# A graph network on one core: in the last layer, 24 of 277 edge blocks take their node rows from one-hot matrix products instead of gathers

## The diff under test

Every 11th block from block 20 on (20, 31, ... 273: 24 blocks, `FETCHED`) is taken out of GpSimd's list. Its 384 node rows come from TensorE: for each of the 49 node tiles VectorE compares the block's 384 source indices, held as integers in every partition (`source_row`), with the tile's 128 node numbers, one per partition (`source_col`), which gives a 128x384 one-hot matrix (`source_hot`). TensorE multiplies it by that tile of the table. The table is needed in SBUF for this, as two float32r terms (the float32 with its 12 low bits cleared, and the rest): `last_halves`. The 98 products of a fetched block add up in bank7, a float32 product adds the edge features' part, ScalarE copies the sum to SBUF (`turned_pre`), TensorE turns it by three transposes into the bank in which `edge_products` would have put its result, and VectorE copies it where `add_features` would have added.

The work for one fetched block is spread over the 11 blocks that end six blocks before it: `portion(i)` names four or five node tiles for each of the blocks 4 to 267, so that 8 or 10 of the products stand in nearly every block of the layer. Twelve one-hot matrices can be in flight (`NHOT`). In the first 13 blocks the table comes back from HBM chunk by chunk and is split (`load_last_rows`, `last_parts`, `last_high_half`). `node_share` moves from bank7 to bank2.

```diff
+FETCH_EVERY, FETCH_FROM, COPY_AFTER, FETCH_LAG = 11, 4, 12, 16
+FETCHED = [FETCH_FROM + FETCH_LAG + FETCH_EVERY * k for k in range(NFETCH)]
+GATHERED = [n for n in range(NB) if n not in FETCHED]
+NHOT = 12
+def portion(i):
+    k, j = divmod(i - FETCH_FROM, FETCH_EVERY)
+    if i < FETCH_FROM or k >= NFETCH:
+        return []
+    return [(k, h) for h in range(NTILE * j // FETCH_EVERY, NTILE * (j + 1) // FETCH_EVERY)]
...
 @@ sync engine, last layer
+                    for c in range(2):
+                        load_last_rows(c)
+                    for k in range(2):
+                        load_sources(k)
...
 @@ gpsimd
+                if l == 3:
+                    nc.gpsimd.iota(source_col_i[:, :], pattern=[[P, NTILE]], base=0, channel_multiplier=1).then_inc(const_built, 1)
-                for n in range(BLOCKS[l]):
+                for n in range(BLOCKS[l]) if l < 3 else GATHERED:
...
-                        after(pool, pre_ready, n - LAPS + 1)
+                        ordinal = GATHERED.index(n)
+                        if ordinal >= LAPS:
+                            pool.wait_ge(pre_ready, GATHERED[ordinal - LAPS] + 1)
...
 @@ scalar, block n
+                        if n < NCH:
+                            last_high_half(n)
+                        for k in fetch_starting(n - COPY_AFTER):
+                            act.wait_ge(fetch_summed, k + 1)
+                            after(act, edge_mm, FETCHED[k - 1] + 1 if k > 0 else 0)
+                            nc.scalar.copy(turned_pre[:, :], bank[7][:, 0:BT * P]).then_inc(fetch_copied, 1)
...
 @@ tensor
+                if n in FETCHED:
+                    pe.wait_ge(fetch_copied, FETCHED.index(n) + 1)
+                    for j in range(BT):
+                        mm = nc.tensor.transpose(edge_bank(n)[:, j * D:(j + 1) * D], turned_pre[:, j * P:(j + 1) * P], ident[:, :])
...
+            def fetch_portion(i):
+                for k, h in portion(i):
...
+                    y = hot_number(k, h)
+                    pe.wait_ge(source_hot_ready, y + 1)
+                    for a in range(2):
+                        mm = nc.tensor.matmul(bank[7][:, 0:BT * P], last_halves[:, h, a, :], source_hot[:, y % NHOT, :],
+                                              start=(h == 0 and a == 0), stop=False)
+                    mm.then_inc(source_hot_used, 1)
+                    if h == NTILE - 1:
+                        nc.tensor.matmul(bank[7][:, 0:BT * P], mw[:, 1, :], efT[:, n // 2 % NEF, n % 2 * BT * P:(n % 2 + 1) * BT * P],
+                                         start=False, stop=True).then_inc(fetch_summed, 1)
...
                             node_share(n - 1)
+                        fetch_portion(n - 1)
                         pe.wait_ge(msg_ready, n + 1)
                         sum_block(3, n)
...
 @@ vector
+                    if n in FETCHED:
+                        after(dve, block_summed, BLOCKS_BEFORE[3] + n - NMSG + 1)
+                        nc.vector.tensor_copy(msg[:, n % NMSG].rearrange("p t d -> p (t d)"), edge_bank(n)[:, 0:BT * D]).then_inc(pre_ready, 1)
+                        return
...
+                def source_hots(i):
+                    for k, h in portion(i):
...
+                        after(dve, source_hot_used, y - NHOT + 1)
+                        nc.vector.tensor_scalar(source_hot[:, y % NHOT, :], source_row[:, k % 2], source_col[:, h:h + 1], None,
+                                                ALU.is_equal).then_inc(source_hot_ready, 1)
...
                             add(n - ADD_LAG)
+                        if n < NCH:
+                            last_parts(n)
+                        source_hots(n)
```

More of the change, by code:

```diff
@@ L165, with fetch_starting, hot_number @@
 EARLY_REST = 128
+FETCH_EVERY, FETCH_FROM, COPY_AFTER, FETCH_LAG = 11, 4, 12, 16
+NFETCH = (NB - 1 - FETCH_FROM - FETCH_LAG) // FETCH_EVERY + 1
+FETCHED = [FETCH_FROM + FETCH_LAG + FETCH_EVERY * k for k in range(NFETCH)]
+GATHERED = [n for n in range(NB) if n not in FETCHED]
+NHOT = 12
+assert FETCHED[-1] < NB and COPY_AFTER >= FETCH_EVERY + 1 and FETCH_LAG >= COPY_AFTER + AHEAD + 1
+def portion(i):
[3 more added lines that the diff above has]
+    return [(k, h) for h in range(NTILE * j // FETCH_EVERY, NTILE * (j + 1) // FETCH_EVERY)]
+def fetch_starting(i):
+    return [k for k in range(NFETCH) if FETCH_FROM + FETCH_EVERY * k == i]
+def hot_number(k, h):
+    return NTILE * k + h
 DIRECT = 2
@@ L236, in staggered, with gnn_kernel @@
                 stage(c, c % 2, JC if c < NCH - 1 else JL)
-def gnn_kernel(nc, x, src_t, dst_t, dst_first, tile_first, edge_T, WlT, bl, WrT, mw1, mb1, uw1, ub1, uw2, ub2, out):
+def gnn_kernel(nc, x, src_t, src_row, dst_t, dst_first, tile_first, edge_T, WlT, bl, WrT, mw1, mb1, uw1, ub1, uw2, ub2, out):
     with ExitStack() as ctx:
@@ L374, in gnn_kernel @@
         hot_left_h = hot_left.bitcast(BF16).rearrange("p (n h) -> p n h", h=2)
+        last_rows_in = [sem(f"last_rows_in{q}") for q in range(2)]
+        source_row_in = [sem(f"source_row_in{q}") for q in range(2)]
+        source_hot_ready = sem("source_hot_ready")
+        source_hot_used = sem("source_hot_used")
+        fetch_summed = sem("fetch_summed")
+        fetch_copied = sem("fetch_copied")
         consts_in = sem("consts_in")
@@ L601, in left_edges, with load_last_rows, load_sources @@
                     sp.wait_ge(s["added"], NCH * NT + 1)
+            def load_last_rows(c):
+                n = JC if c < NCH - 1 else JL
+                after(sp, st[2]["half1_ready"], NCH + c - 1 if c > 1 else 0)
+                sp.dma_start(xin[:, c % 2, 0:n], node_rows(table[3], c, n)).then_inc(last_rows_in[c % 2], 16)
+            def load_sources(k):
+                n = FETCHED[k]
+                after(sp, source_hot_ready, NTILE * (k - 1))
+                sp.dma_start(source_row[:, k % 2], src_row[0:1, n * BT * P:(n + 1) * BT * P].to_broadcast([P, BT * P])
+                             ).then_inc(source_row_in[k % 2], 16)
             def write_out(c):
@@ L635, in _ @@
                         load_edges(h)
+                        for c in (at + 2, at + 3):
+                            if c < NCH:
+                                load_last_rows(c)
+                        for n in (at, at + 1):
+                            for k in fetch_starting(n + 8):
+                                if k >= 2:
+                                    load_sources(k)
                         for n in (at, at + 1):
@@ L1093, in node_share @@
                 after(pe, st[4]["z_ready"], c)
-                nc.tensor.matmul(bank[7][:, 0:n * P], uw[:, 0, :], hT[:, cols(c, n)], start=True, stop=True).then_inc(st[4]["z_mm"], 1)
+                nc.tensor.matmul(bank[2][:, 0:n * P], uw[:, 0, :], hT[:, cols(c, n)], start=True, stop=True).then_inc(st[4]["z_mm"], 1)
             def chunk_convolve(k):
@@ L1555, in add_features, with last_parts @@
                                             gath[:, BT * place:BT * (place + 1), :].rearrange("p t d -> p (t d)"), ALU.add).then_inc(pre_ready, 1)
+                def last_parts(c):
+                    n = JC if c < NCH - 1 else JL
+                    if c == 0:
+                        dve.wait_ge(st[3]["hn_turned"], NCH)
+                    dve.wait_ge(last_rows_in[c % 2], 16 * (c // 2) + 16)
+                    after(dve, st[2]["half0_ready"], NCH + c - 1 if c > 1 else 0)
+                    nc.vector.tensor_scalar(hn[:, c % 2, 0:n].bitcast(I32), xin[:, c % 2, 0:n].bitcast(I32), -(1 << LOW_BITS), None,
+                                            ALU.bitwise_and).then_inc(st[2]["high_ready"], 1)
+                    dve.wait_ge(st[2]["high_ready"], NCH + c + 1)
+                    nc.vector.tensor_tensor(last_halves[:, c * JC:c * JC + n, 1, :], xin[:, c % 2, 0:n], hn[:, c % 2, 0:n],
+                                            ALU.subtract).then_inc(st[2]["half1_ready"], 1)
+                def source_hots(i):
+                    for k, h in portion(i):
+                        if k == 0 and h == 0:
+                            dve.wait_ge(const_built, 6)
+                            step(nc.vector.tensor_copy(source_col[:, :], source_col_i[:, :]))
+                            for q in range(2):
+                                dve.wait_ge(table_in[3][q], 16 * -(-(NCH - q) // 2))
+                        if h == 0:
+                            dve.wait_ge(source_row_in[k % 2], 16 * (k // 2) + 16)
+                        y = hot_number(k, h)
+                        after(dve, source_hot_used, y - NHOT + 1)
+                        nc.vector.tensor_scalar(source_hot[:, y % NHOT, :], source_row[:, k % 2], source_col[:, h:h + 1], None,
+                                                ALU.is_equal).then_inc(source_hot_ready, 1)
                 if l == 2:
```

43 lines of the change are left out of this document (34 added, 9 removed).

## The program it belongs to

```
h = relu(layernorm(x))
msg_in = concat([h[src], edge_features], axis=1)        # 106250 x 256
messages = silu(msg_in @ mw1 + mb1)                     # 106250 x 128
aggregated = segment_sum(messages, dst, num_segments=N) # 6250 x 128
upd_in = concat([h, aggregated], axis=1)
updated = silu(upd_in @ uw1 + ub1) @ uw2 + ub2
x = x + h + updated
```

## The kernel as it stood

| | |
|---|---|
| median of 3 runs | 2480.08 us (2478.36 to 2483.4) |
| the profiled execution, its own time | 2479.29 us |
| its span in the trace | 2477.5 us |
| busy over the span: PE, DVE, ACT, POOL | 81%, 44%, 45%, 76% |
| the last layer's gathers | 831, issued from 1425.3 to 2462.8 us |

### One profiled run, no edit

How to read it: one execution, slowest core, us unless ns; L and a number is a source line. 1 busy time by engine, 2 the same in 40 slices (tenths; PEclk the granted TensorE clock), 3 DMA queues, 4 the chain that set the end, 5 groups by cost and what they waited for, 6 DMA issues and landing times.

```text
span 2477.5 us, 39166 instructions
## 1 busy us (share of the span) xinstructions
PE 1996.9 (81%) x10734; PEld 1522.4 (61%) x10734; DVE 1079.1 (44%) x3131; ACT 1108.0 (45%) x2015; POOL 1884.2 (76%) x2550
## 2 busy tenths in 40 slices
PE   1599998888799889899999777777787778877776
PEld 0244544444377777587778557677776677766765
DVE  8877877776533323634444422222222222222222
ACT  4776766665487767587677421111111111111111
POOL 4488888888488888588888077777777777777775
PEclk9789999999999999999999885555555555555555
DMA  4388988787577778487778333343333333334332
GB/s 122 112 307 278 308 281 272 265 284 244 204 243 245 243 220 254 133 273 232 230 244 264 120 109 103 109 109 110 108 109 108 111 108 108 109 106 112 108 104 55
DMA packets 262388, 443.69 MB, mean 179 GB/s; under 512 B 34708, under 2 KB 211031, under 8 KB 255511
## 3 DMA queue, kind: packets, MB, share of 16 engines
q1 hardware_dynamic: 196744, 259.07, 34.5%
q0 software_dynamic: 58224, 119.35, 16.9%
q10 hardware_dynamic: 7200, 62.72, 6.4%
HBM read 360.58 MB, written 80.42 MB: 178 GB/s over the span
## 4 chain that ended last, share of the span: by engine, by line
POOL 59%; issue 16%; PE 15%; DVE 6%; ACT 2%; DMA 2%; DVEq 1%; POOLq 0%; ACTq 0%
POOL gath L772 53%; PE bank L1056 7%; POOL early_rest L778 5%; PE bank L1006 2%; DMA gath<-table,src_sb 1%; PE bank L1086 1%; PE bank L1064 1%; DMA table<-shared 0%; PE bank L1101 0%; ACT shared L898 0%; PE bank L1238 0%; DVE acc L1714 0%; ACT unit L517 0%; PE bank L1102 0%; PE bank L1239 0%
## 5 line engine op out<-in xcount | busy, mean ns | idle before, releaser
L772 POOL DMA_INDIRECT gath<-table,src_sb x1644 | 1599.5, 973 | 447.7 <-issue 441.3
L1006 PE MATMUL bank<-onehot,msg 128*128 128x31 f32 x1662 | 383.1, 384 | 249.7 <-DVE onehot L1460 173.3
L1006 PEld LDWEIGHTS bank<-onehot,msg 128*128 128x128 f32 x1662 | 362.8, 315 | 310.9 <-ACT msg L944 309.1
L944 ACT ACTIVATE msg<-msg 128x384 f32<-128x384 f32 x277 | 144.7, 523 | 884.8 <-DVE msg L1554 884.8
L1056 PE MATMUL bank<-unit,halves 128*128 128x500 f32 x1960 | 510.6, 408 | 17.8 <-ACT unit L517 12.2
L517 ACT CAST unit<-region 128x500 fp32r<-128x500 f16 x840 | 454.4, 606 | 125.3 <-PE bank L1056 122.2
L1554 DVE TENSOR_TENSOR msg<-bank,gath 128x384 f32<-128x384 f32 x277 | 154.4, 557 | 694.1 <-issue 378.0
L861 ACT CAST shared<-bank 128x490 f32 x600 | 373.5, 623 | 175.5 <-PE bank L1028 141.7
L1086 PE MATMUL bank<-mw,region 128*128 128x128 f32 x1662 | 428.3, 428 | 1.2 <-DVE shared L1601 1.2
L1056 PEld LDWEIGHTS bank<-unit,halves 128*128 128x128 f32 x1960 | 362.7, 194 | 93.2 <-ACT unit L517 22.4
L1086 PEld LDWEIGHTS bank<-mw,region 128*128 128x128 f32 x1662 | 371.7, 320 | 12.8 <-issue 11.7
(11 more groups left out here) (149 smaller groups left out, 1361.1 us busy)
## 6 DMA issues: line engine op xcount, KB each, us to landing
region<-counts SPq DMA_DIRECT2D x196, 875.0 KB
counts<-shared ACTq DMA_DIRECT2D x50, 1225.0 KB
region<-in_edge_T SPq DMA_DIRECT2D x138, 384.0 KB, 3.3
gath<-table,src_sb POOLq DMA_INDIRECT x1644
table<-shared SPq DMA_DIRECT2D x36, 256.0 KB, 2.3
table<-parts SPq DMA_DIRECT2D x12, 384.0 KB, 2.6
acc<-in_x SPq DMA_DIRECT2D x12, 256.0 KB, 5.2
shared<-in_x SPq DMA_DIRECT2D x12, 256.0 KB, 7.1
```

The lines of the kernel that those rows point to most:

```text
L772: pool.indirect_dma_start(out=(gath if l > 0 else gath_parts)[:, BT * place + j, :], out_offset=None, in_=table[l], in_offset=bass.Indirec ...
L944: nc.scalar.activation(msg[:, n % NMSG], msg[:, n % NMSG], ACT.Silu).then_inc(msg_ready, 1)
L1006: mm = nc.tensor.matmul(summed_in(l, n)[:, 0:W], of, onehot[:, n % HOTS, j, :], start=(j == 0), stop=(j == BT - 1))
```

## Forecast, written ahead of the run

The prediction took GpSimd's own issue of gathers as the bound: 2479.3 us, less 89.9 for removed gathers, plus 43 for gathers lengthened by comparisons, plus 1 for the start, gives 2433, range 2388 to 2515.

## Timing with the edit

Change in run time: -2.4%.

| | us | ratio to before, 95% interval |
|---|---|---|
| before | 2480.35 (2478.36 to 2483.4, 4 runs) | |
| changed kernel | 2422.16 (2420.61 to 2423.35, 4 runs) | 0.9764 (0.9747 to 0.9781) |
| forecast | 2433 (2388 to 2515) | 0.981 |

The profiled execution has a span of 2419.6 us, 57.9 less than before.

The account below looks back on a forecast made before the run.

Parts of the forecast that it names:

- The gain: Last layer: 72 gathers leave GpSimd's list at 1.249 us each, saving 89.9 us, all on the path.
- GpSimd beside VectorE: Last layer: VectorE's comparisons lengthen each of 759 gathers by 57 ns, costing 43 us.
- the start: Before the last layer's first gather: the iota and the wait for the first chunk cost 1 us.
- undisturbed GpSimd: Rival, last layer: comparisons do not lengthen gathers, so the time is 2390 us; chance 0.2.
- holding for whole runs: Rival, last layer: each run of comparisons holds one gather per gathered block, 2544 us, or 2719 by the skill's rule; chance 0.13.
- The comparison: VectorE, last layer: a 384-column comparison takes 0.36 us, 0.33 from one to the next, 1.5 us a block, hidden.
- the cast: Trace row of a 500-column VectorE cast into float32r, 669 ns, read as not of the fast two-port kind.
- Slow comparisons: Rival: comparisons at 0.52 us leave GpSimd perhaps undisturbed but make VectorE about 3.6 us a block, 2440 us; chance 0.1.
- TensorE: Last layer: 384-column products 0.18 us apart, clock near full with drops, about 85% busy, cost 0 under the gathers.
- The clock rival: Last layer: TensorE's clock keeps falling; at half the time on the lower level 2538 us; chance 0.14.
- The seven places cover the first blocks: Blocks 0 to 12: GpSimd's seven places ahead of VectorE cover 1.5 us of lag from splitting the table.

Follow-up runs that it names:

- other doses: Changed kernel with one product a tile instead of two, or a fetched block every 22nd or every 9th block instead of 11th: 2416.82, 2453.74 and 2405.88 us.
- e4: Changed kernel with source indices in three rows with gaps, so that comparisons run in the slow form: 2401.67 us, ratio 0.967 to before.
- the last experiment: Changed kernel with all comparisons in the slow form and a fetched block every 10th block instead of every 11th: 2390.46 us, ratio 0.9647 to before.

## Review

### Why the prediction was right, step by step

- *The gain*, 89.9 us, all of it on the path: right. Removal alone gave 91.0.
- *GpSimd beside VectorE*, 57 ns a gather and 43 us: the right mechanism, mis-sized. It measured 39 ns and 29.6 us, so the term was 13 us too high; the start, 2.5 us for 1, gives 1.5 of that back, most of it by the scatter of the start and so by luck, and the two together are the 11 to 12 us by which the forecast missed. I had spread the first layer's 105 ns in proportion to VectorE's busy share. What does not carry over is the price under one comparison: from 200 to 600 us the 212 gathers that overlap that layer's comparisons (16-bit, 540 columns) took 1084 ns on average, here it is 1005. Why is not shown.
- *Its two rivals*: undisturbed GpSimd (2390) fell with the 983 ns; holding for whole runs (2544 and 2719) fell too, apart from five rare gathers of other doses. The Trainium skill's rule ("SBUF — State Buffer", section "SBUF: two separate sides") is about one operation, which keeps GpSimd out until it ends; I had stretched it to whole runs to get 2719. Read as it stands, the trace of the changed kernel agrees with it: only the fast form disturbed GpSimd, and no gather there took over 0.28 us more than 944 ns, less than the 0.33 us from one comparison to the next. The five gathers that waited for a whole run are beyond what it says of one operation.
- *The comparison*, 0.33 from one to the next: right (five in 1.74 us, of which the last one's record is 0.41), though each record is 421 ns, not 362. The number was lucky: I took it from four 16-bit comparisons of 540 columns, and from their whole 1.33 us with the tail of the last. The row that I read as the slow kind, the cast, was read rightly: with three rows in and one run out, e4's comparisons were slow too, 0.52. The condition as the prediction puts it, an even outermost dimension, is not the whole of it: its row of 831 columns has an odd count in and out and was of the fast kind.
- *Slow comparisons* as a rival (2440): its first half, GpSimd undisturbed, is what e4 shows. What failed is VectorE's 3.3 us a block, summed from durations, with 0.3 for waits on top: in e4 the kernel got faster, 2401.67 us, and GpSimd had no wait beyond its own 0.3 us. By the start-to-start distances of the last experiment it would be 4.45 x 0.52 + 0.72 = 3.0. This step hid the better version from me.
- *TensorE*: 0.18 a product, clock near full with drops: right; 91% busy, not 85%. The clock rival fell: the granted clock was 0.96, and between 0.82 and 1.00 in every other kernel that has new products.
- *The seven places cover the first blocks*: right, no gather of the layer comes later than 0.4 us after the one before it has ended.

### What to carry to other kernels

When one engine's instruction stream is the bound, take instructions out of that stream and pay on engines whose room is real, but ask of every operation put beside it how it touches that engine: here a slower form of the same comparison gave back some 20 us. Look at single instructions for this and not at their mean: the mean moved by 39 ns, while a third of the gathers had not moved at all, and when a gather starts within a run of comparisons decides what it pays. An engine that looks 77% busy at a clock of 0.52, as TensorE did here, may have room for twice the work, since its clock can rise with it. To judge whether an engine will fit its period, add start-to-start distances, not durations.

### What the runs showed of the hardware

- A comparison of 384 integers into float32r was issued every 0.33 us in the fast form and every 0.52 us when its source was three rows with gaps and its output one run; gathers issued beside it took 983 and 951 ns on average, 944 with neither. In the fast form only the gathers that overlapped a comparison were longer (1005 against 944 ns), those that started 0.30 to 0.40 us into a run of comparisons were not (944), and five of the 1503 of two kernels were held for a whole run (1.37 to 2.03 us).
- TensorE's granted clock in the same stretch of the program was 0.52 to 0.54 at 77% to 82% busy without the new products, and 0.82 (every 22nd block), 0.96 (every 11th) and 0.99 (every 9th) with them. At 0.99 TensorE was busy 98% and the layer still ran at GpSimd's pace.
- Float32r products of 384 columns stood 0.18 us apart (ten in 1.82 us), those of 500 columns some 0.23, at a clock near full; the two are nearly as their columns.
